# The ends of two grouped attention loops, taken head by head, and a fifth split pair

**Profiler page.** The page is one execution under the profiler, slowest core; times in us unless marked ns, Lnnn a source line. Parts: engine busy times, 40 slices in busy tenths (PEclk is TensorE's granted clock), DMA queues, the critical chain, the costliest instruction groups (busy, mean ns, idle before and its releaser), DMA issues.

```text
span 1517.9 us, 26886 instructions
## 1 busy us (share of the span) xinstructions
PE 1394.5 (92%) x8097; PEld 1211.5 (80%) x8104; DVE 1080.7 (71%) x1930; ACT 700.0 (46%) x1393; POOL 854.7 (56%) x871
## 2 busy tenths in 40 slices
PE   6787799789999999999968899999999999999958
PEld 5555687678888888888857798989898989898846
DVE  6687776577877878788664677676767676767754
ACT  4884562444544545445323544443444453535411
POOL 3922353666766767666364575747475665757340
PEclk9999899999999999999989899999999999999979
DMA  4100351577767868777741566564747474746640
GB/s 159 50 1 15 140 179 49 190 232 234 263 217 258 260 214 274 223 247 253 260 143 42 184 199 191 165 220 141 247 129 245 152 228 152 231 142 215 210 130 28
DMA packets 200464, 269.88 MB, mean 178 GB/s; under 512 B 12594, under 2 KB 144050, under 8 KB 199890
## 3 DMA queue, kind: packets, MB, share of 16 engines
q1 hardware_dynamic: 200402, 269.12, 55.1%
HBM read 167.36 MB, written 101.71 MB: 177 GB/s over the span
## 4 chain that ended last, share of the span: by engine, by line
PE 69%; DVE 9%; issue 8%; ACT 5%; POOL 4%; DMA 4%; POOLq 0%; SPq 0%; ACTq 0%; another core or an unknown queue 0%; DVEq 0%
PE bank L756 18%; PE bank L757 17%; PE bank L758 17%; PE bank L892 8%; PE bank L1969 3%; DMA moved<-PR 2%; PE bank L1996 2%; ACT P L1651 1%; PE bank L858 1%; POOL PR L1244 1%; POOL WQh L1177 1%; DVE negm L1103 1%; PE bank L1878 1%; DMA WOraw<-in_wo 1%; DVE XN L694 1%
## 5 line engine op out<-in xcount | busy, mean ns | idle before, releaser
L1244 POOL TENSOR_SCALAR PR<-PR,lrec 128x768 f32<-128x768 f32 x256 | 242.0, 946 | 323.0 <-DVE lrec L1108 322.5
L1116 DVE STREAM_TRANSPOSE PT<-PD 128x768 f32<-128x768 f32 x256 | 248.1, 970 | 31.6 <-DMA PD<-moved 29.4
L984 ACT ACTIVATE PR<-bank,nmx,qsc 128x768 f32<-128x768 f32 x128 | 127.0, 992 | 237.9 <-DVE nmx L1100 213.9
L988 ACT ACTIVATE PR<-bank,negm 128x768 f32<-128x768 f32 x128 | 115.4, 902 | 208.5 <-DVE negm L1103 201.1
L892 PE MATMUL bank<-PT,V 128*128 128x256 f32 x768 | 178.5, 382 | 17.5 <-issue 17.5
L756 PE MATMUL bank<-KTh,qTh 128*128 128x512 f32 (+1 forms) x512 | 181.6, 355 | 12.5 <-ACT PR L988 4.5
L757 PE MATMUL bank<-KTl,qTh 128*128 128x512 f32 (+1 forms) x512 | 173.5, 339 | 0.0
L758 PE MATMUL bank<-KTh,qTl 128*128 128x512 f32 (+1 forms) x512 | 172.9, 338 | 0.0
L892 PEld LDWEIGHTS bank<-PT,V 128*128 128x128 f32 x768 | 142.7, 192 | 36.1 <-issue 18.7
L1103 DVE TENSOR_REDUCE negm<-bank 128x1 f32<-128x768 f32 x128 | 121.1, 946 | 25.8 <-PE bank L758 23.7
L756 PE MATMUL bank<-PTh,Vh 128*128 128x256 f32 x384 | 115.2, 300 | 20.4 <-issue 14.1
(11 more groups left out here) (267 smaller groups left out, 3694.8 us busy)
## 6 DMA issues: line engine op xcount, KB each, us to landing
moved<-PR SPq DMA_DIRECT2D x256, 384.0 KB, 3.0
PD<-moved SPq DMA_DIRECT2D x256, 384.0 KB, 3.6
WQraw<-in_wq SPq DMA_DIRECT2D x64, 256.0 KB, 3.8
WOraw<-in_wo SPq DMA_DIRECT2D x64, 256.0 KB, 4.3
WKVraw<-in_wkv SPq DMA_DIRECT2D x16, 512.0 KB, 5.0
GUraw<-in_gu SPq DMA_DIRECT2D x8, 896.0 KB, 5.2
WDraw<-in_wd SPq DMA_DIRECT2D x7, 512.0 KB, 3.5
C2raw<-in_ctx SPq DMA_DIRECT2D x1, 2048.0 KB, 10.6
```

Source lines behind the costliest of these rows:

```text
L984: act.activation(dst, src, ACT.Exp, bias=nmx[:, t % 4:t % 4 + 1], scale=qsc[:, h % 2, qt:qt + 1], accum_out=lsum[:, t % 4:t % 4 + 1]).then ...
L988: act.activation(dst, src, ACT.Exp, bias=negm[:, t % 4:t % 4 + 1], accum_out=lsum[:, t % 4:t % 4 + 1]).then_inc(s.exp_done, 1)
L1116: v.transpose(dst.rearrange("p k (c j) -> p c k j", c=4), PD[:, t % 4, :].rearrange("p (c k i) -> p c k i", c=4, i=32))\
L1244: pool.tensor_scalar(PR[:, t % 4, :], PR[:, t % 4, :], lrec[:, t % 4:t % 4 + 1], 1.0, ALU.mult, ALU.mult).then_inc(s.pn, 1)
```

**Old kernel.**

| what | us |
|---|---|
| median of 3 runs (1517.62 to 1520.63) | 1519.17 |
| the profiled execution's own time | 1519.7 |
| its span | 1517.9 |
| TensorE busy in the span | 1394.5 (92%) |
| VectorE busy in the span | 1080.7 (71%) |
| ScalarE busy in the span | 700.0 (46%) |
| TensorE busy in 460 to 700, the middle of the first loop | 238.19 of 240 |
| VectorE busy in the same stretch | 189.08 of 240 |
| TensorE busy in 900 to 1400, the middle of the second loop | 497.17 of 500 |
| TensorE busy in 750 to 760, 780 to 790, 800 to 810 | 7.92, 8.19, 7.73 of 10 each |
| TensorE busy in 1440 to 1450, 1450 to 1460, 1490 to 1500 | 7.62, 6.03, 6.35 of 10 each |

**Task.**

```python
# block 4: 32 query heads, 8 key/value heads of 128; 512 cached keys and the 256 own keys
k_full = jnp.concatenate([k_cache[block_idx].reshape(-1, NKV, HD), k[0]], axis=0)
attn = jax.nn.softmax(jnp.einsum('bhld,bhtd->bhlt', qh, k_full) / sqrt(HD), axis=-1)
x = x + jnp.einsum('bhlt,bhtd->bhld', attn, v_full)...reshape(b, l, NH * HD) @ wo.T
# block 5: keys of a context of 512 tokens and of the 256 latents, for each of two batches
kv = jnp.concatenate([context, latents], axis=1)
q, k = rms_norm(latents @ Wq, q_norm_w), rms_norm(kv @ Wk, k_norm_w)
x = x + softmax(q k^T / sqrt(HD)) (kv @ Wv) @ Wo
# block 6
x = x + (x_n @ W.T + b) + sum over experts of gate * lora(x_n)       # x_n = layernorm(x)
```

**Modification.**

- In the epilogue of both loops TensorE multiplies the output weights head by head: after pair 5 heads 0 and 1 of all four tiles, after pair 6 head 2, after pair 7 head 3, accumulating in four banks of their own. VectorE's part of the epilogue is written out in a fixed order.
- Five of eight pairs of the first loop (0, 1, 2, 4, 6) take three fp32r products in place of four (0, 2, 4, 6). Pair 0 of the first group of each loop and pair 6 of the last group of the first loop are plain.
- The context is split into high and low parts partly in the last group of the first loop, and the second loop's prologue projects the four blocks of context keys (0, 1, 3, 4) ahead of the two of the stream (2, 5), with LN5's transposes after the third.
- In the last group of the first loop the context is loaded at step 4, not 6, and the second loop's first weights are loaded and split there. In the last group of the second loop the last block's weights are loaded at step 8, not 6; its bias is loaded on another semaphore.
- After the second loop the linear layer's first tile starts when two tiles of LN6 are turned, and the gates are computed after its second.

The diff, cut to its core:

```diff
@@ -539,16 +539,19 @@
             A.halves, A.halves_before, A.vh_step = halves, halves_before, vh_step
             return A
-        def context_hi(act, t):
-            if t == 0:
+        def context_hi(act, kind, t):
+            k = t - 12
+            if kind != "last" or k not in range(KC - 1):
+                return
+            if k == 0:
                 act.wait_ge(ld_ctxT, 16)
                 act.wait_ge(A4.s.v_copied, NKV)
                 act.wait_ge(A4.s.q_lo, REP * NKV)
-            if t < KC - 1:
-                act.activation(XCh[:, t, :].rearrange("p (b s) -> p b s", b=2)[:, :, 0:CTX],
-                               CTXraw[:, t, :, :], ACT.Copy).then_inc(ctx_hi, 1)
+                act.wait_ge(A4.s.lo_part, parts(A4, NKV - 1))
+            act.activation(XCh[:, k, :].rearrange("p (b s) -> p b s", b=2)[:, :, 0:CTX],
+                           CTXraw[:, k, :, :], ACT.Copy).then_inc(ctx_hi, 1)
         def context_lo(v, t):
             if t < KC - 1:
...
@@ -612,11 +620,11 @@
         A4 = attention(0, False, OwnSems(sem, "a4", False), a["wq1"], a["wkv1"], a["wo1"],
                        2, 6, 2, (14, 2, 4, 10), (9, 11), XTh, XTl, cols4, wk4,
-                       (0, 2, 4, 6), 0, 4)
+                       (0, 1, 2, 4, 6), 0, 4)
         A5 = attention(NKV, True, OwnSems(sem, "a5", True), a["wq2"], a["wkv2"], a["wo2"],
                        12, 12, 4, (12, 1, 4, 8), (7, 9, 10, 10, 11, 12), XCh, XCl, cols5, wk5,
-                       (0, 1, 2, 3), 5 * NKV, 4)
+                       (0, 1, 2, 3), 6 * NKV - 2, 4)
         LN1, LNQ, LNF, LN4, LN5, LN6 = range(6)
...
@@ -665,15 +673,26 @@
                 eng.wait_ge(ctx_lo, KC - 1)
                 eng.wait_ge(ctx_pool, 2)
-                cached_attention_added(eng)
-            if i == 2:
+                eng.wait_ge(shared.q_lo, REP * NKV)
+                eng.wait_ge(shared.x_acc, NT * (NKV - 1))
+            if i == 3:
+                if eng is nc.tensor:
+                    cached_attention_added(eng)
                 turn_tiles(eng, LN5, range(NT))
-                if eng is nc.tensor:
-                    eng.wait_ge(xt_lo, low(LN5))
+            if i == 4 and eng is nc.tensor:
+                eng.wait_ge(xt_lo, low(LN5))
         A4.enter, A5.enter = enter4, enter5
         A4.wq1_steps, A5.wq1_steps = (10, 15), (9, 12)
+        A4.wo_steps, A5.wo_steps = (9, 10, 12, 13), (9, 10, 11, 13)
+        A4.last_pool, A5.last_pool = context_pool_hi, lambda pool, t: None
+        FIRST_BLOCKS = (0, 1, 3, 4, 2, 5)
+        FIRST_NEEDS = (2, 5, 5, 6)
+        A4.kv_block, A4.needs = lambda kind, i: i, lambda kind, i: A4.scaled[i]
+        A5.kv_block = lambda kind, i: FIRST_BLOCKS[i] if kind == "pro" else i
+        A5.needs = lambda kind, i: FIRST_NEEDS[i] if kind == "pro" else A5.scaled[i]
         A4.next_norm, A4.next_hi, A4.next_lo, A4.enter_pool = LN5, context_hi, context_lo, enter4_pool
         A5.next_norm, A5.next_hi, A5.next_lo, A5.enter_pool = LN6, last_hi, last_lo, enter5_pool
         A4.enter_sp, A5.enter_sp = feed_forward_added, lambda sp: None
...
@@ -778,14 +797,21 @@
         def parts(A, G):
-            n = len(A.halves) + 1 if A.halves else 0
-            return A.halves_before + n * (G - A.g0)
+            return A.halves_before + (len(A.halves) + 1) * (G - A.g0)
+        def value_part(kind, A, g):
+            return parts(A, g) + (1 if kind == "first" else 0)
+        def whole(kind, p):
+            return kind == "first" and p == 0 or kind == "epi"
         def halved(kind, A, step, g, t):
             for j, p in enumerate(A.halves):
                 s = 2 * p + LAG + 1
-                if s % NQT == t and present(kind, -(s // NQT)):
+                if s % NQT == t and present(kind, -(s // NQT)) and not whole(kind, p):
                     step(g - s // NQT, j, p)
         def by_token(x, b):
...
@@ -877,13 +903,14 @@
                 elif what == "pv":
                     h, b = i // 2, i % 2
                     pe.wait_ge(s.v_copied, G + 1)
-                    if i in A.halves:
-                        pe.wait_ge(s.lo_part, parts(A, G) + A.halves.index(i) + 2)
+                    split = i in A.halves and not whole(kind, i)
+                    if split:
+                        pe.wait_ge(s.lo_part, parts(A, G) + A.halves.index(i) + 1)
                     else:
                         pe.wait_ge(s.m_turned, NQT * G + 2 * i + 2)
                     bank_free(kind, u, g)
                     base = KT6 * b if A.n_tiles > KT6 else 0
-                    if i in A.halves:
+                    if split:
                         ins = three(pe, m[:, 0:2 * P],
                                     [(Vh[:, base + k, :], Vl[:, base + k, :], PTh[:, k, :],
                                       PTl[:, i % 2, k, :]) for k in range(KT6)])
...
@@ -918,8 +945,36 @@
                                   KTh[:, base + lo:base + hi], KTl[:, base + lo:base + hi])])
                 ins.then_inc(s.s_done, 1)
+            def heads(G, t, hs):
+                return three(pe, PS[t], [(oTh[h][:, t * P:(t + 1) * P], oTl[h][:, t * P:(t + 1) * P],
+                                          WOh[h][:, :], WOl[h][:, :]) for h in hs],
+                             start=hs[0] == 0, stop=hs[-1] == REP - 1)
+            def drain(G):
+                item("epi", ("pv", 5, -1), G + 1)
+                pe.wait_ge(s.wo_split, REP * G + REP)
+                pe.wait_ge(s.o_lo, 8 * G + 4)
+                for t in range(NT):
+                    if t % 2 == 0:
+                        pe.wait_ge(s.exp_done, NQT * G + NQT - 1 + t // 2)
+                    heads(G, t, (0, 1))
+                item("epi", ("pv", 6, -1), G + 1)
+                pe.wait_ge(s.o_lo, 8 * G + 6)
+                for t in range(NT):
+                    heads(G, t, (2,))
+                item("epi", ("pv", 7, -1), G + 1)
+                for t in range(NT):
+                    if t % 2 == 0:
+                        pe.wait_ge(s.o_lo, 8 * G + 7 + t // 2)
+                    heads(G, t, (3,)).then_inc(s.wo_done, 1)
             def body(kind, g):
                 own = kind in ("first", "mid", "last")
+                if kind == "epi":
+                    drain(g - 1)
+                    return
                 for t in range(NQT):
                     if own:
                         scores(g, t)
...
@@ -1076,14 +1136,6 @@
                 else:
                     v.wait_ge(s.wo_done, NT * G + i + 1)
                     v.tensor_tensor(X[:, i, :], X[:, i, :], m, ALU.add).then_inc(s.x_acc, 1)
-                    if kind == "epi":
-                        v.wait_ge(s.x_acc, NT * G + i + 1)
-                        norm_stats(v, A.next_norm, i)
-                        if i >= 1:
-                            normalise(v, A.next_norm, i - 1, xn_done)
-                        if i == NT - 1:
-                            normalise(v, A.next_norm, i, xn_done)
             def maxes(g, t):
                 n = NQT * g + t
...
@@ -1117,9 +1169,36 @@
                             PD[:, t % 4, :].rearrange("p (c k i) -> p c k i", c=4, i=32))\
                     .then_inc(s.m_turned, 1)
-            def values_low(g):
-                v.wait_ge(s.hi_part, parts(A, g) + 1)
+            def drain(G):
+                turned(G, 11)
+                recip(G, NQT - 1)
+                for u in plan.late[NQT - 1]:
+                    item("last", u, G)
+                A.next_lo(v, 0)
+                turned(G, 12)
+                item("epi", ("pv", 5, -1), G + 1)
+                A.next_lo(v, 1)
+                turned(G, 13)
+                A.next_lo(v, 2)
+                turned(G, 14)
+                turned(G, 15)
+                item("epi", ("pv", 6, -1), G + 1)
+                item("epi", ("pv", 7, -1), G + 1)
+                for i in range(NT):
+                    v.wait_ge(s.wo_done, NT * G + i + 1)
+                    v.tensor_tensor(X[:, i, :], X[:, i, :], PS[i], ALU.add).then_inc(s.x_acc, 1)
+                    v.wait_ge(s.x_acc, NT * G + i + 1)
+                    norm_stats(v, A.next_norm, i)
+                    if i >= 1:
+                        normalise(v, A.next_norm, i - 1, xn_done)
+                    if i >= 2 and A.next_norm == LN6:
+                        turn_dve(v, LN6, i - 2)
+                normalise(v, A.next_norm, NT - 1, xn_done)
+            def values_low(kind, g):
+                v.wait_ge(s.hi_part, value_part(kind, A, g))
                 for lo, hi, src in values(A, g):
                     ins = v.tensor_tensor(Vl[:, lo:hi, :], src, Vh[:, lo:hi, :].bitcast(F32),
                                           ALU.subtract)
...
@@ -1268,26 +1350,29 @@
                 if kind == "epi":
                     return
                 more = kind != "last"
+                follows = more or not A.normed
                 for t in range(1, NQT):
                     norm(g, t - 1)
+                    if not more:
```

(140 more changed lines are left out.)

9 lines of the change are left out of this document (1 added, 8 removed).

**After the run.** Change in run time: -2.4%.

| | before | after |
|---|---|---|
| median of four runs, us | 1518.88 | 1481.74 |
| lowest to highest, us | 1517.62 to 1520.63 | 1480.32 to 1484.0 |
| span of the profiled execution, us | 1517.9 | 1480.7 |
| TensorE busy, us | 1394.5 | 1387.4 |
| VectorE busy, us | 1080.7 | 1084.8 |

The ratio is 0.9756, 95% interval 0.9739 to 0.9773: 37.1 us less. TensorE's own work fell by only 7.1 us, so most of the gain is waiting that went.

What follows compares the result with a forecast made beforehand. TensorE, busy over 99%, paces the middle of both loops; at the ends the chain from last score tile to next normalisation counts. Loops 2 + first end 14 + second end 14 = 30 us less: 1489 us, range 1477 to 1503.

Steps and rivals of the forecast that it cites:

- Second end: Behind the second loop's last tiles, TensorE stands still 14.02 us; three fillers together were to save 14 us.
- output products by head: At the second end, the heads' products were to take about 8 us of TensorE's standing still.
- later weights: At the second end, loading weights later so their wait doesn't block the queue of tiles: 3 us.
- earlier linear layer: At the second end, the linear layer begun after two tiles: 3 us.
- First end: Between the loops, output products fill TensorE's waits and context keys cover LN5's latency: 14 us with both.
- head order and the plain pair: First end: three quarters of the output products fill waits, and pair 6 needs no split: 9 us.
- context keys ahead: First end: context keys projected ahead cover LN5's latency, which ended only at 810.1: 5 us.
- Context load: First end: the 9.52 us store, stretched by the context load, stays but comes earlier; nothing counted.
- Loops: Both loops' middles: TensorE sets the pace, so five more split pairs at 0.43 save about 2 us.
- The rival in which VectorE is late by 2 us a group: Fifth split pair delays maxima, context's split the last turns (20 us at ends): near 1525 us; chance of slower 0.05.

**Why the prediction was right in the sum, and where its steps failed.**

It forecast 1489 us in a range of 1477 to 1503; measured were 1481.74. The gain is 37.1 us, forecast were 30. That the sum came so close is partly luck, for its parts missed in both directions: the first loop's last group and the crossing gave 18.4 us where 14 were forecast, the second loop's last group and the end 10.6 where 14 were, the middle groups of the loops 0.3 where about 2 were, and nearly 8 us lie where nothing was forecast. No single cause makes the gain. The largest that was isolated is a semaphore: in the kernel before, ScalarE's and VectorE's split of small weights waited for a bias load that is issued behind everything else, and the last turns of the second attention stood behind it. With only that load put on another semaphore, the kernel before took 1508.64 us, 13.5 less by the ratio, of which 10.4 lie in the second loop's last group and the end.

- **Second end (last group of the second loop and all behind it), forecast 14 us.** It gave 10.6. The step that failed is the cause: output products by head were to fill TensorE's 14.02 us of standing still, 8 us, with later weights giving 3 and an earlier linear layer 3. TensorE stood still because the last turns came late: VectorE waited 8.2 us for the bias load ahead of them, and its small subtractions then took 5.0 us longer beside GpSimd's split of weights, which had waited for the same load. With that load alone moved in the kernel before, this stretch took 119.5 us, and with the whole change 119.2 (129.9 before), so the three forecast terms together added no more than 0.3. With the bias put back on the common semaphore in the changed kernel, head order and all, the end took 65.1 us, as before (65.9). With the changed kernel's products put back tile by tile the end took only 2.7 us more, and not 8. The traces say why: VectorE's first addition to the stream comes 8.3 us after the end of the last turn in the kernel before and 8.0 in the changed one, and its additions and norms take 11.4 us, spread between the products, or 10.0, in one run behind them. The whole change moves the one by 0.3 us and the other by 1.4. In all, 44.9 us pass from the end of the last turn to the end of the kernel before, 42.9 with the change and 42.3 with the bias alone (from the turns' starts and lengths: 1471.19 + 1.81, 1435.13 + 2.68, 1461.59 + 0.98, and the spans). The row read as "TensorE stands still" named no waiter; the list of waits of the same trace has the bias load by name.
- **First end (from the first loop's last tiles to the second loop's first), forecast 9 us for head order and the plain pair, 5 for context keys ahead.** The mechanism was right. With the changed kernel's products tile by tile the crossing from one loop to the other took 6.8 us more. With the key blocks in their order it took 6.3 more, about 1 of it ahead of these blocks; GpSimd's step and a load were put back along with them. The crossing gained 12.6. That the order by head pays here, and not at the second end, fits that TensorE has the context keys to do next and need not wait for the norm; this is argued. The plain pair was not tried alone.
- **Context load, "nothing counted".** The forecast had the 9.52 us store of a tile, stretched by this load, stay and only come earlier. That step failed: in the changed kernel no store stands in the chain of waits there, and the first loop's last group gained 5.8 us. With the context loaded at step 6 again a store of 6.12 us was back in the chain, 2.4 of the 5.8 us were lost, and up to 1.9 in the crossing. What made the rest of the 5.8 stays open.
- **Loops, forecast about 2 us from five more split pairs at 0.43.** The six middle groups of the first loop gave 0.4, those of the second nothing. With four split pairs in place of five the first took 374.6 us and not 374.0. The step that failed: a saving on the busiest engine was taken for a saving of time. TensorE's busy time fell from 238.19 to 235.95 of 240 us, and the difference became waiting, in part for keys that GpSimd scales. With GpSimd's split of the output weights moved back to step 11 and a load of weights to step 6, the six groups took 370.4 us with five pairs, where the kernel before took 374.4 with four: the pair is then worth 0.66 us a group, and one of two other lines of the same change took it back. Which of the two is open. The rival in which VectorE is late by 2 us a group did not come about: the groups got no longer.
- **Not forecast.** The first loop's first group gained 5.2 us and the second's 2.2. In the first, putting back GpSimd's step and the load cost 1.5, and four split pairs cost nothing; the other 3.7 stay open, with the first pair made plain as one candidate that was not tried. The second's first group varied by 2.4 between kernels that are alike there, so nothing is built on it.

**What to carry to other kernels.**

Where one wait counts several loads on a semaphore, it lasts until the latest of them has landed (8.4 us on ScalarE here), so a late, unimportant load (a bias added at the very end) must not be counted with an early, needed one. When an engine stands still at an end, follow the wait through every in-order engine to the load or instruction at its root before pricing what could fill the gap; if the root goes, the filler is worth little. A product saved on a saturated engine is time saved only if no other engine's in-order step now arrives last; look at each group's period, not at busy time.

**What the runs showed of the hardware.**

VectorE's small subtraction of 32 x 512 took 0.64 us with the bias alone, where it began just ahead of GpSimd's large split, and 4.16 us in the kernel before, where it started at 1465.90 while GpSimd was at this:

```profile
1465.01 4.51 POOL L1584 TENSOR_TENSOR W1l<-W1raw,W1h 128x2048 fp32r<-128x2048 f32 x1
```

GpSimd's instruction ends at 1469.52, and VectorE's at 1470.06, 0.54 us later. The changed kernel has the same once more: 2.87 us, with the turns of the last tiles behind it:

```profile
1430.07 4.59 POOL L1667 TENSOR_TENSOR W1l<-W1raw,W1h 128x2048 fp32r<-128x2048 f32 x1
...
1432.34 2.87 DVE L600 TENSOR_TENSOR BMl<-BMraw,BMh 32x512 fp32r<-32x512 f32 x1
1435.13 2.68 DVE L1168 STREAM_TRANSPOSE PT<-PD 128x768 f32<-128x768 f32 x3
```

Here GpSimd's ends at 1434.66 and VectorE's at 1435.21, 0.55 us later. The two overlap by different lengths, and both times VectorE's ends about half a microsecond behind GpSimd's, which fits an instruction that stood still until GpSimd was done and then ran. With the bias alone the order was the other way: VectorE's began at 1455.31, 0.06 us ahead of GpSimd's first large one, and GpSimd's took 2.34 us, where it took 1.90 in the kernel before:

```profile
1455.37 2.34 POOL L1581 TENSOR_SCALAR W1h<-W1raw 128x2048 fp32r<-128x2048 f32 x1
```

The Trainium skill, in "SBUF — State Buffer", section "Who interferes with whom", says that a VectorE instruction with two inputs in SBUF contends with a GpSimd instruction that reads SBUF, that the ports they share are an exclusive lock, and that the order of issue decides which of them blocks. The traces agree: the same instruction took 0.64 us when it began ahead of GpSimd's, and 2.87 and 4.16 us when it began behind. So the change still has some 2 us of this wait ahead of its last turns; moving it away was not tried.
